# Reordering the start and the gates of an attention-and-experts kernel, and splitting its feature weights into 64-column halves

**Profile.** The page is one execution under the profiler, slowest core; times in us unless marked ns, Lnnn a source line. Parts: engine busy times, 40 slices in busy tenths (PEclk is TensorE's granted clock), DMA queues, the critical chain, the costliest instruction groups (busy, mean ns, idle before and its releaser), DMA issues.

```text
span 498.2 us, 10809 instructions; the slowest of 8 cores (491.9 to 498.2 us)
## 1 busy us (share of the span) xinstructions
PE 474.3 (95%) x3505; PEld 404.0 (81%) x3505; DVE 330.1 (66%) x602; ACT 282.9 (57%) x508; POOL 113.5 (23%) x103
## 2 busy tenths in 40 slices
PE   4699998899999999999999999999999999999995
PEld 4578986798889989899897888878787888888874
DVE  3458348888787977788583433667666776777664
ACT  2447244765668566685768445555555565555542
POOL 4063230500403031310141122222222222222300
PEclk8789789999999999999999999999999999999999
DMA  7943013100101001002020111112111211110002
GB/s 202 304 102 109 3 16 70 44 3 2 44 2 45 1 5 41 1 1 88 1 64 23 45 33 51 43 43 64 43 43 44 63 42 45 46 61 21 2 1 84
DMA packets 12725, 24.27 MB, mean 49 GB/s; under 512 B 1152, under 2 KB 5376, under 8 KB 12544
## 3 DMA queue, kind: packets, MB, share of 16 engines
q1 hardware_dynamic: 12096, 22.42, 15.7%
q10 hardware_dynamic: 576, 1.17, 0.9%
HBM read 20.44 MB, written 1.05 MB: 43 GB/s over the span
## 4 chain that ended last, share of the span: by engine, by line
PE 85%; DVE 6%; issue 3%; ACT 3%; DMA 1%; DVEq 0%; POOL 0%; ACTq 0%; POOLq 0%
PE ps L586 23%; PE ps L588 22%; PE ps L587 22%; PE ps L657 5%; PE ps L735 4%; PE ps L687 3%; PE ps L712 2%; PE ps L758 1%; PE ps L720 1%; DMA xb<-in_x 1%; PE ps L702 1%; DVE pr L1105 1%; DVE rmax L1103 1%; DVE rsum L1114 1%; PE ps L790 1%
## 5 line engine op out<-in xcount | busy, mean ns | idle before, releaser
L975 ACT ACTIVATE slots_l<-ps,consts 128x512 f32<-128x512 f32 x80 | 55.1, 690 | 94.7 <-PE ps L588 92.3
L571 POOL TENSOR_TENSOR mixed_l<-rows_x,mixed_h 128x512 fp32r<-128x512 f32 x40 | 51.9, 1299 | 172.0 <-ACT mixed_h L966 172.0
L1228 DVE TENSOR_TENSOR slots_l<-slots_l 128x512 f32<-128x512 f32 x64 | 44.3, 692 | 55.8 <-ACT slots_l L975 55.8
L1234 DVE TENSOR_TENSOR wl<-slots_l,wh 128x512 fp32r<-128x512 f32 x80 | 54.9, 686 | 30.2 <-ACT wh L986 30.2
L586 PE MATMUL ps<-wh,mixed_h 128*128 128x512 f32 x160 | 63.1, 395 | 2.3 <-DVE wl L1234 2.3
L586 PE MATMUL ps<-xh,mixed_h 128*128 128x512 f32 x160 | 62.7, 392 | 0.0
L588 PE MATMUL ps<-wh,mixed_l 128*128 128x512 f32 x160 | 62.5, 391 | 0.0
L587 PE MATMUL ps<-wl,mixed_h 128*128 128x512 f32 x160 | 62.5, 391 | 0.0
L588 PE MATMUL ps<-xh,mixed_l 128*128 128x512 f32 x160 | 62.4, 390 | 0.0
L587 PE MATMUL ps<-xl,mixed_h 128*128 128x512 f32 x160 | 62.3, 389 | 0.0
L1046 DVE COPY kv<-ps 64x256 f32<-64x256 f32 (+1 forms) x72 | 44.7, 641 | 15.7 <-ACT kv L878 8.5
(11 more groups left out here) (149 smaller groups left out, 956.9 us busy)
## 6 DMA issues: line engine op xcount, KB each, us to landing
rows_x<-in_block_w SPq DMA_DIRECT2D x40, 256.0 KB, 2.6
wst<-in_pair_w SPq DMA_DIRECT2D x8, 512.0 KB, 6.1
rows_x<-slots_l SPq DMA_DIRECT2D x32, 64.0 KB
featw<-in_feat_w SPq DMA_DIRECT2D x1, 1536.0 KB, 18.4
slots_l<-in_x SPq DMA_DIRECT2D x2, 512.0 KB, 13.0
acc<-in_own SPq DMA_DIRECT2D x1, 1024.0 KB, 21.9
out<-acc SPq DMA_DIRECT2D x4, 256.0 KB, 2.3
consts<-in_consts ACTq DMA_DIRECT2D x1, 566.0 KB, 13.5
```

The lines of the kernel that those rows point to most:

```text
L571: nc.gpsimd.tensor_tensor(ffn_l[:, k % SLOTS, :], stage[:, k % SLOTS, :], ffn_h[:, k % SLOTS, :].bitcast(F32), ALU.subtract).then_inc(bloc ...
L975: nc.scalar.activation(hid[:, n % 2, :], psum("h", k, t), ACT.Silu, bias=bias[:, k:k + 1]).then_inc(*free_of(("h", k, t)))
L1228: nc.vector.tensor_tensor(src, src, cwb[:, r % 2, t * FT:(t + 1) * FT], ALU.mult).then_inc(hid_scaled, 1)
L1234: nc.vector.tensor_tensor(gw[:, n % 2, :], hid[:, n % 2, :], gh[:, n % 2, :].bitcast(F32), ALU.subtract).then_inc(g_ready, 1)
```

**Timings so far.**

- median time: 501.59 us
- profiled execution: time, span: 499.83 us, 498.2 us
- span of the eight cores: 491.9 to 498.2 us
- TensorE (PE) busy: 474.3 us, 95% of the span
- VectorE (DVE) busy: 330.1 us, 66%
- ScalarE (ACT) busy: 282.9 us, 57%
- GpSimd (POOL) busy: 113.5 us, 23%
- TensorE's share of the chain that ended last: 85%

**Computes.**

```python
xn = layernorm(x)
q, k, v = heads(xn @ w_q), heads(xn @ w_k), heads(xn @ w_v)
# 4 local heads: bucket attends to itself and its two neighbours
local = softmax(bq @ around(bk).T) @ around(bv)
# 12 other heads: buckets mixed by gates from bucket sums
feats = concat([bq.sum(tokens), bk.sum(tokens)])
R = softmax(relu(feats @ sort_w))
sink = softmax(bq @ concat([R @ bk, bk]).T * 64**-0.5) @ concat([R @ bv, bv])
attn = concat([local, sink]) @ w_out + b_out
ffn = sum_of_8_chosen(weight * (silu(xn @ w1 + b1) @ w2 + b2)) + shared_experts(xn)
out = x + attn + ffn
```

**Modification.** The list of steps is reordered at the start: the low half of the second own part (`xt` 1) comes ahead of the statistics of the third, the first keys come ahead of the third part's normalisation, the first queries and then the first values come ahead of the later transposes, and the third `warm` step moves behind the fourth transpose. The first keys are computed in two halves of 256 tokens, each waiting only for its own part. The first `warm` step has 20 matmuls instead of 8, in another PSUM bank. Statistics and normalisation of the last input part (`stats` 5, `norm` 5), formerly around the features, come right after the halo of pair 0. The feature product takes its weights in two halves of 64 columns. The sort logits and the gates move ahead of other output work.

```diff
 
-    s = [("stats", 0), ("norm", 0), ("stats", 1), ("norm", 1), ("splitw", 0), ("warm", 0), ("xt", 0), ("warm", 1), ("stats", 2), ("xt", 1), ("norm", 2),
-         ("warm", 2), ("kv", 0, 0, 0), ("xt", 2), ("stats", 3), ("norm", 3), ("q", 0, 0), ("xt", 3), ("stats", 4), ("kv", 0, 1, 0), ("norm", 4),
-         ("masks",), ("kv", 0, 0, 1), ("q", 0, 1), ("xt", 4), ("kv", 0, 1, 1), ("halo", 0), ("sums", 0), ("splitw", 1), ("splitwo", 0)]
+    s = [("stats", 0), ("norm", 0), ("splitw", 0), ("warm", 0), ("stats", 1), ("norm", 1), ("xt", 0), ("warm", 1), ("xt", 1), ("kv", 0, 0, 0),
+         ("stats", 2), ("norm", 2), ("q", 0, 0), ("xt", 2), ("stats", 3), ("norm", 3), ("kv", 0, 1, 0), ("xt", 3), ("warm", 2),
+         ("stats", 4), ("kv", 0, 0, 1), ("norm", 4), ("q", 0, 1), ("xt", 4), ("masks",), ("kv", 0, 1, 1), ("halo", 0), ("stats", 5), ("norm", 5),
+         ("sums", 0), ("splitw", 1), ("splitwo", 0)]
     for n in LOCAL_UNITS:
...
     s += [("seed",), ("max", 0, 1), ("exp", 0, 1), ("max", 0, 2), ("exp", 0, 2), ("kv", 1, 0, 0), ("max", 0, 0), ("exp", 0, 0), ("kv", 1, 0, 1),
           ("max", 0, 3), ("exp", 0, 3), ("inv", 0, 1), ("mul", 0, 1), ("q", 1, 0), ("inv", 0, 2), ("mul", 0, 2), ("sums", 1), ("q", 1, 1), ("inv", 0, 0),
           ("mul", 0, 0), ("inv", 0, 3), ("mul", 0, 3), ("kv", 1, 1, 0), ("pt", 0, 1), ("kv", 1, 1, 1), ("splitwo", 1), ("pt", 0, 2), ("halo", 1), ("pv", 0, 1),
-          ("pt", 0, 0), ("pv", 0, 2), ("prepare",), ("pt", 0, 3), ("stats", 5),
-          ("feat",), ("op", 0, 1), ("pv", 0, 0), ("logits", 0), ("op", 0, 2), ("norm", 5), ("logit",), ("pv", 0, 3), ("logits", 1), ("op", 0, 0),
-          ("ldp", 3), ("gate",), ("turnl", 0), ("op", 0, 3), ("splitw", 2), ("v2", 1, 0), ("s", 1, 0), ("v2", 1, 1), ("s", 1, 1),
+          ("pt", 0, 0), ("pv", 0, 2), ("prepare",), ("pt", 0, 3),
+          ("feat",), ("op", 0, 1), ("pv", 0, 0), ("logits", 0), ("logit",), ("op", 0, 2), ("gate",), ("pv", 0, 3), ("logits", 1), ("op", 0, 0),
+          ("ldp", 3), ("turnl", 0), ("op", 0, 3), ("splitw", 2), ("v2", 1, 0), ("s", 1, 0), ("v2", 1, 1), ("s", 1, 1),
           ("v2", 1, 2), ("s", 1, 2), ("v2", 1, 3), ("s", 1, 3)]
...
-WARM_UPS, WARM_BANK = (8, 3, 3), 3
+WARM_UPS, WARM_BANK = (20, 3, 3), 7
 Y_BANK, FFN_BANKS = 0, range(4, BANKS)
 
 
...
                     last = passes(outp, (wh[:, p % 2, cols], wl[:, p % 2, cols]), (xhi(c), xlo(c)), c == 0, c == DC - 1)
                 return last
 
+            def first_keys():
+
+                wait_free("kv", 0, 0, 0)
+                pe.wait_ge(w_split, 1)
+                for t2 in range(2):
+                    toks = slice(t2 * D, (t2 + 1) * D)
+                    wait_evicted(pe, "xt", t2)
+                    last = project(psum("kv", 0, 0, 0)[:, toks], 0, 1, *(lambda c, x=x: x[:, c, toks] for x in (xh, xl)))
+                full(last, "kv", 0, 0, 0)
+
             def own_tokens(p, i):
                 pe.wait_ge(w_split, p + 1)
                 if p == 0:
...
                 full(project(psum("q", p, i), p, 0, *own_tokens(p, i)), "q", p, i)
 
             def keys_values(p, h, i):
+                if (p, h, i) == (0, 0, 0):
+                    first_keys()
+                    return
                 wait_free("kv", p, h, i)
                 full(project(psum("kv", p, h, i), p, 1 + h, *own_tokens(p, i)), "kv", p, h, i)
 
...
                     for at in range(2):
                         to = psum("feat")[:, (2 * n + at) * OWN_B:(2 * n + at + 1) * OWN_B]
                         for c in range(DC):
-                            last = pe.matmul(to, featw[:, n, c, at], xs[:, c, :], start=c == 0, stop=c == DC - 1)
+                            for s in range(2):
+                                last = pe.matmul(to[half(s)], featw[:, n, c, at, half(s)], xs[:, c, :], start=c == 0, stop=c == DC - 1)
                 full(last, "feat")
 
             def sort_logits():
```

**Effect.** The kernel now needs 1.7% less time.

The changed kernel takes 492.88 us (median of 6 runs) against 501.29 us of the kernel before beside it: a ratio of 0.983, 95% interval 0.9815 to 0.9845, or 8.5 us less. One execution in six of either kernel fell into a slower state of the chip (530.87 and 532.04 us), which the medians count and the ratios leave out, so the medians lie 8.4 us apart. The spans of the eight cores lie at 487.8 to 490.7 us in the profiled execution, those of before at 491.9 to 498.2 us; the median core fell by 4.9 us (495.2 to 490.3), the slowest, which sets the time, by 7.5 us.

A forecast was written before the change was run, and what follows sets the result against it. TensorE was taken to bound the changed stretch and almost all after it. Terms 3.7 (features) + 1 (clock) + 1.5 (gates) + 1 (start) - 1.2 (normalisation) = 6.0 us: 501.6 to 495.6 us, range 492.0 to 499.5 us.

The forecast's parts named there:

- The features and the clock behind them: Feature product as 96 records of 64 columns, 3.7 us less; clock staying up for part of the products behind, 1 us.
- what TensorE saves reaches the end: TensorE bounds the changed stretch and almost all that follows, so its savings there should reach the kernel's end.
- The price of 39 ns a record: 16 records of 64 columns took 0.69 us, some 39 ns each; the features' 96 records thus about 3.8 us.
- The gates and the last part's normalisation: Sooner gates put VectorE ahead, saving 1.5 us of TensorE idle; normalisation ahead of the first softmax costs 1.2 us.
- TensorE's wait in one stretch of ten microseconds: TensorE idles 1.82 us in 90 to 100 us; sooner gates were to save 1.5 us of it.
- The cost ahead of the first softmax: Last part's normalisation, about 2.6 us, now precedes the first softmax; TensorE waits for that softmax perhaps 1.2 us.
- The start: Third own part waits longer; second key product fits into TensorE's 3.32 us wait for the fourth part: 1 us gained.
- the second key product: At the start, it fits into the 3.32 us that TensorE waited for the fourth part.
- The slower case: Fourth part 2 us later, clock low in own projections, late softmax stalling TensorE 3 us: near 503.5 us; chance 0.06.

**Why the range held while two terms of the prediction missed.**

The forecast was 495.6 us, 6.0 us less; measured were 492.88 us, 8.5 us less by the ratio. The main cause of the gain is twofold, and the halves are alike: the feature product in alternating column halves gave 4.0 us alone, and the gates together with the moved normalisation gave 4.1 us alone. The reordered start took about 2.4 us back: with it and without it, all else equal, one chip gave 495.09 and 492.66 us. With the start put back both parts together gave 9.3 us by the medians (490.16 against 499.47 us); less 2.4 us that is 6.9 us, against 8.4 us measured by the medians. The two come from two chips, on which the kernel before took 499.47 and 501.29 us, and the intervals of the two gains (7.7 to 10.1 us and 7.8 to 9.3 us) are wide enough for such a gap; what is left between them was not traced.

**The features and the clock behind them, forecast at 3.7 + 1 us, measured at 4.0 us.** The sum was about right, its split was not. The product was priced at the profiled core's 7.56 us, which is the product at a falling clock; on cores whose clock held through it, it takes 5.44 us, and with narrow weights it drops to 2.99 us on all eight cores. The rest is the clock: behind the wide product the granted clock is 0.62 to 0.89 of the upper level (2.4 GHz) from 58 to 70 us, over the eight cores, and with twice as many narrow matmuls it is 1.00 on all of them. With one column half after the other, which gives no shorter product (5.58 us), the changed kernel with its start put back took 492.66 us, where the same kernel with wide features took 495.19 us: about 2.5 us for the clock, by ratios 0.9862 against 0.9917 on two chips; in single executions the stretch from the features to the first product on sorted keys fell by 1.2 us in the median of the cores (37.8 to 36.6 us) and by some 2.8 us on the three slowest. Putting the halves in turn took the time on to 490.16 us, another 2.5 us by the medians, again on another chip, and the stretch to 34.0 us.

The forecast also took it that what TensorE saves reaches the end. Alone it did so only in part: between the end of the features and the sorted keys TensorE then waited 4.2 us instead of 3.8 us (medians), mostly for VectorE, and with the gates moved as well 1.4 us. The price of 39 ns a record was borrowed from products that alternate between column halves as well, so it was right for the wrong reason: the width was named, and the alternation did it. The Trainium skill, in "TensorE: Matmul & The Clock Gate", section "LDWEIGHTS (loading the stationary operand)", says that a load takes its columns divided by 1.2, in ns; that is an estimate of 107 ns for 128 columns and 53 ns for 64, and the rows come near it with 113 and 58 ns a record. The Trainium skill, in "TensorEngine Tiling (Array Packing)", section "Key Properties", says that different tiles can load and multiply in parallel; the 31 ns of a record in alternating halves agree.

**The gates and the last part's normalisation, forecast at 1.5 - 1.2 us, measured at 4.1 us.** This is the term that was most mis-sized. The forecast counted TensorE's wait in one stretch of ten microseconds, 1.82 us; from 70 to 100 us the kernel before has 3.8 us of it (26.21 of 30 us worked), and all but 0.2 us went, while in the changed kernel a new wait of 1.2 us for VectorE came between 58 and 70 us. It left out the clock further on, which averaged 0.94 from 70 to 100 us on five of the eight cores before and 1.00 on all eight with this part changed alone. It took the normalisation as pure cost and did not see what it did in its old place: a square root between exponentials made ScalarE load two tables, 1.28 us each, one of them inside the gates, and it held back a weight split of GpSimd so that it ran beside the gates' subtraction, 1.44 us instead of 0.36 us. Which share the gates' own new place has was not tried apart. The cost ahead of the first softmax, forecast at 1.2 us, was real and smaller: from the halo (the keys and values of the neighbouring buckets) to the features the kernel took 21.1 us instead of 20.4 us on every core, 0.7 us. The features began 1.4 us later after the first statistics (46.8 against 45.4 us), but half of that had come before the halo, ahead of the moved step. The Trainium skill, in "ScalarE: Activation LUTs", section "What ACT_TABLE_LOAD costs", gives about 1.28 us for the load and 1.38 us more to drain. The rows agree with the load and show no further gap, since the function starts 1.30 us after its load began; here the measurement decides, and a load cost 1.3 us.

**The start, forecast as a gain of 1 us, measured as a loss of 2.4 us.** The step that failed: a product moved forward (the one on the first values, which the forecast calls the second key product) was to fit into TensorE's wait of 3.32 us for the fourth part and so gain time. It runs ahead of that wait now, and the wait stands behind it, 3.44 us long, since the chain that ends it was put back too: ScalarE evicts the first keys before it takes the third part's square root (at 18.89 us instead of 16.22 us, in the two kernels compared next, on cores with first statistics at 8.10 and 7.92 us), and the third part holds up the fourth on VectorE. On one chip, and with all else equal (both with the column halves one after the other), the kernel with this start took 495.09 us and the one with the old start 492.66 us; of these 2.4 us the traces show 1.7 us ahead of the features (medians of the cores), 1.3 us of it by the halo. The forecast said that the parts would come later, and did not carry it through to the end of the halo.

The slower case (a fourth part 2 us later, a low clock in the own projections, a stall of 3 us at the late softmax) named steps that are there and made them too large: the fourth part came 1.3 us later, the clock from 30 to 36 us was below 1.00 on four of the eight cores of the changed kernel (0.87 to 0.99) and on none with the old start put back, and the moved normalisation cost 0.7 us. That the range of 492.0 to 499.5 us held is in part luck: a gain at the gates that was forecast too small by some 4 us and a start that came out 3.4 us worse than forecast partly cancelled. The time also fell more than the median core's span (8.5 against 4.9 us, the span from one execution each); where the clock falls differs from core to core, and the slowest one sets the time. That the steadier clock narrows the cores is a reading of these spans, not a test.

**What to carry to other kernels.**

Splitting a weight load by columns pays when neighbouring matmuls change sides (2.99 us here against 5.44 us); one side after the other costs as much as the whole (5.58 us). Before a step is moved, look at what its instructions do to the engines around it: a square root between exponentials cost two table loads of 1.28 us, and an eviction queued ahead of a statistics step delayed every step behind it. A wait is filled only if the work that ends it is not moved back by the filling.

**What the runs showed of the hardware that was not expected.**

- Matmuls with 64-column weights, 32 moving columns and fp32 operands take 31 ns a record in alternating column halves, 58 ns in one half after the other; with 128 columns they take 113 ns, all at the upper clock level.
- The granted clock fell behind 48 records of wide features on all eight cores (0.62 to 0.89 from 58 to 70 us), and did not fall behind 96 narrow records that took as long (1.00 on all cores).
- A VectorE subtraction of 128x192 took 0.36 us with GpSimd idle and 1.22 to 1.97 us beside a GpSimd subtraction over the eight cores before (2.00 to 2.02 us with the narrow features alone). In all sixteen cases it ended 0.2 us after GpSimd's, so its length followed what was left of that instruction.
